# Filler products in TensorE's fixed order: 29 in more places, in place of 18

**Profile.** The page is one execution under the profiler, slowest core; times in us unless marked ns, Lnnn a source line. Parts: engine busy times, 40 slices in busy tenths (PEclk is TensorE's granted clock), DMA queues, the critical chain, the costliest instruction groups (busy, mean ns, idle before and its releaser), DMA issues.

```text
span 147.1 us, 4668 instructions; the slowest of 8 cores (144.1 to 147.1 us)
## 1 busy us (share of the span) xinstructions
PE 137.2 (93%) x1735; PEld 114.7 (78%) x1735; DVE 118.6 (81%) x258; ACT 92.5 (63%) x202; POOL 61.7 (42%) x67
## 2 busy tenths in 40 slices
PE   4899799899999999999999999999999999999980
PEld 4796678487788889888787898867888898887860
DVE  3075977999999995779998799999997856765774
ACT  3255829478877465773668849968564579048750
POOL 2054795978995650000057641964882000000000
PEclk9999959999999999999999999999999999999999
DMA  2899994030102131000003000204201000000001
GB/s 40 239 295 319 292 325 104 0 72 2 38 4 56 25 72 36 4 0 4 2 0 77 0 7 0 66 14 94 52 2 41 0 4 0 4 0 4 2 22 53
DMA packets 5733, 8.74 MB, mean 59 GB/s; under 512 B 656, under 2 KB 2832, under 8 KB 5712
## 3 DMA queue, kind: packets, MB, share of 16 engines
q1 hardware_dynamic: 5712, 8.45, 21.2%
HBM read 5.64 MB, written 0.28 MB: 40 GB/s over the span
## 4 chain that ended last, share of the span: by engine, by line
PE 62%; DVE 19%; issue 9%; ACT 5%; DMA 2%; DVEq 1%; SPq 0%; ACTq 0%
PE ps L463 48%; PE ps L472 14%; DMA x_in<-in_xT 2%; DVE R L1113 2%; DVE nt L1026 2%; DVE qsin L1019 2%; ACT L726 2%; DVE ksin L1040 2%; DVE prob L1057 1%; DVE qcos L1021 1%; DVE kcos L1042 1%; DVE hid L1104 1%; ACT gel L884 1%; ACT sq L799 1%; DVE vexp L981 1%
## 5 line engine op out<-in xcount | busy, mean ns | idle before, releaser
L463 PE MATMUL ps<-wqkv,lsplit 128*128 128x512 f32 x90 | 26.5, 421 | 0.8 <-DVE lsplit L1009 0.5
L1206 POOL TENSOR_TENSOR kr<-kcos,ksin 128x512 f32<-128x512 f32 x10 | 12.8, 1282 | 31.3 <-DVE kcos L1042 31.3
L463 PEld LDWEIGHTS ps<-wqkv,lsplit 128*128 128x128 f32 x90 | 15.8, 192 | 4.9 <-issue 1.6
L853 ACT ACTIVATE pT<-ps 128x512 f32<-128x512 f32 x20 | 11.3, 595 | 9.8 <-PE ps L472 7.0
L1194 POOL TENSOR_TENSOR qr<-qcos,qsin 128x512 f32<-128x512 f32 x10 | 12.8, 1278 | 7.0 <-DVE qcos L1021 7.0
L1048 DVE TENSOR_REDUCE smax<-ps 128x4 f32<-128x512 f32 x20 | 13.0, 680 | 2.2 <-PE ps L463 2.2
L726 ACT ACT_TABLE_LOAD x10 | 12.8, 1283 | 0.9 <-PEq L1291 0.7
L463 PE MATMUL ps<-fx,w 128*128 128x256 f32 (+7 forms) x72 | 13.0, 327 | 0.2 <-DVE R L1113 0.2
L1057 DVE TENSOR_TENSOR prob<-ps,smax 128x512 f32<-128x512 f32 x20 | 13.0, 680 | 0.1
L463 PEld LDWEIGHTS ps<-VB,pT 128*64 128x64 f32 x160 | 10.1, 137 | 2.6 <-issue 2.5
L463 PEld LDWEIGHTS ps<-fx,w 128*128 128x128 f32 (+1 forms) x72 | 10.6, 178 | 1.7 <-issue 0.5
(11 more groups left out here) (118 smaller groups left out, 325.1 us busy)
## 6 DMA issues: line engine op xcount, KB each, us to landing
VB<-V SPq DMA_DIRECT2D x19, 130.0 KB, 2.3
wqkv_in<-in_wqkv SPq DMA_DIRECT2D x6, 256.0 KB, 6.1
w_in<-in_w SPq DMA_DIRECT2D x1, 682.0 KB, 10.8
ltab<-in_ltab SPq DMA_DIRECT2D x2, 320.0 KB, 6.3
arot<-in_arot SPq DMA_DIRECT2D x1, 640.0 KB, 9.7
wo<-in_wo SPq DMA_DIRECT2D x1, 512.0 KB, 11.9
awt<-in_awt SPq DMA_DIRECT2D x1, 384.0 KB, 7.4
w<-in_w SPq DMA_DIRECT2D x1, 384.0 KB, 12.7
```

The costliest lines, as they stand in the source:

```text
L463: return nc.tensor.matmul(out_, l, r, start=start, stop=stop, skip_group_check=True)
L853: nc.scalar.activation(pT[:, grp, :], ps[:, B_PT[n], :], ACT.Exp).then_inc(l_exp[grp], 1)
L1206: g.tensor_tensor(kr[:, i % 2, :], kcos[:], ksin[:], ALU.add).then_inc(l_kadd, 1)
```

**Timings so far.**

| | us |
|---|---|
| time, median of 3 runs | 149.0 (148.83 to 149.07) |
| the profiled execution's own time | 148.94 |
| its span on the slowest core, core 5 | 147.1 |
| spans of cores 0 to 7 | 144.9, 146.9, 144.1, 144.3, 144.2, 147.1, 145.8, 144.3 |
| mean granted TensorE clock of cores 0 to 7 | 1.000, 0.988, 0.992, 1.000, 1.000, 0.988, 1.000, 1.000 |
| TensorE busy on core 5 | 137.2 (93%) |
| VectorE, ScalarE, GpSimd busy | 118.6, 92.5, 61.7 |
| share of TensorE in the chain that ended last | 62% |

**Reference program.**

```python
xn = _layernorm(x, axis=-1)                    # x: (4, 1024, 128)
s = _L0_attn_ref(xn, Wqkv, Wout)               # 16 heads of 8, rotary, causal blocks of 32 tokens
g = _silu(_L0_ffn_ref(xn, ...))                # two layers:
#   h = shift_token(x); q, k, v = split(h @ wqkv); q, k = l2norm(q) * qs, l2norm(k) * ksc
#   q, k = rotary_xpos(q, k); o = local_attention(q, k, v)   (8 heads of 64, windows of 64)
#   x = x + o @ wo
#   h = layernorm(shift_token(x)) * lg + lb; a, g = split(h @ w1 + b1)
#   x = x + (a * gelu(g)) @ w2 + b2
return x + s * g
```

**Modification.** One filler's place becomes several. Two more stand ahead of n_centre:0 (six in place of four), eighteen in place of twelve between n_variance:0 and q_project:0, two in place of one behind k_project:0, a new one ahead of n_variance:1 and a new one ahead of the last attention output projection, a_out_project:4. With the one between n_centre:0 and n_variance:0, which stays, that makes 29 numbered fillers in place of 18. The bank of the last, 6, was written by f_down:4 and is read by f_add:4 on VectorE, so that filler waits for f_add:4. The other steps and their order are the same on every engine.

```diff
-B_WARM = (0, 0, 0, 0, 1, 2, 2, 2, 2, 2, 2, 2, 2, 2, 2, 2, 2, 2)
+B_WARM = (0, 0, 0, 0, 0, 0, 1, 2, 2, 2, 2, 2, 2, 2, 2, 2, 2, 2, 2, 2, 2, 2, 2, 2, 2, 2, 2, 4, 6)
...
 PE_STEPS = """
-    warm:0 warm:1 warm:2 warm:3 n_centre:0 warm:4 n_variance:0 warm:5 warm:6 warm:7 warm:8 warm:9 warm:10 warm:11
-    warm:12 warm:13 warm:14 warm:15 warm:16 q_project:0 k_project:0 warm:17 n_centre:1 n_centre:2 n_variance:1
-    n_variance:2 a_project:0 a_project:1 a_project:2 a_project:3 a_values:0 a_project:4 a_project:5 a_project:6
+    warm:0 warm:1 warm:2 warm:3 warm:4 warm:5 n_centre:0 warm:6 n_variance:0 warm:7 warm:8 warm:9 warm:10 warm:11
+    warm:12 warm:13 warm:14 warm:15 warm:16 warm:17 warm:18 warm:19 warm:20 warm:21 warm:22 warm:23 warm:24
+    q_project:0 k_project:0 warm:25 warm:26 n_centre:1 n_centre:2 warm:27 n_variance:1 n_variance:2 a_project:0
+    a_project:1 a_project:2 a_project:3 a_values:0 a_project:4 a_project:5 a_project:6 a_project:7 v_project:0
...
-    a_out_project:3 a_out_project:4
+    a_out_project:3 warm:28 a_out_project:4
 """
```

More of the change, by code:

```diff
@@ L113 @@
 PE_STEPS = """
-    warm:0 warm:1 warm:2 warm:3 n_centre:0 warm:4 n_variance:0 warm:5 warm:6 warm:7 warm:8 warm:9 warm:10 warm:11
-    warm:12 warm:13 warm:14 warm:15 warm:16 q_project:0 k_project:0 warm:17 n_centre:1 n_centre:2 n_variance:1
-    n_variance:2 a_project:0 a_project:1 a_project:2 a_project:3 a_values:0 a_project:4 a_project:5 a_project:6
-    a_project:7 v_project:0 q_project:1 k_project:1 a_project:8 a_project:9 f_bias:0 q_project:2 q_project:3
-    v_project:1 k_project:2 q_turn:0 f_bias:1 a_project:10 k_turn:0 k_project:3 a_project:11 q_project:4 k_turn:1
@@ L119 @@
[L119 to L128, removed]
@@ L129 @@
-    output:6 k_turn:9 scores:8 f_centre:3 q_turn:9 p_turn:14 p_turn:15 f_variance:3 scores:9 p_turn:16 p_turn:17
-    values:7 f_ups:9 f_ups:10 f_ups:11 o_turn:7 values:8 output:7 p_turn:18 p_turn:19 o_turn:8 a_values:4 values:9
+    warm:0 warm:1 warm:2 warm:3 warm:4 warm:5 n_centre:0 warm:6 n_variance:0 warm:7 warm:8 warm:9 warm:10 warm:11
+    warm:12 warm:13 warm:14 warm:15 warm:16 warm:17 warm:18 warm:19 warm:20 warm:21 warm:22 warm:23 warm:24
+    q_project:0 k_project:0 warm:25 warm:26 n_centre:1 n_centre:2 warm:27 n_variance:1 n_variance:2 a_project:0
@@ new lines @@
+    a_project:1 a_project:2 a_project:3 a_values:0 a_project:4 a_project:5 a_project:6 a_project:7 v_project:0
+    q_project:1 k_project:1 a_project:8 a_project:9 f_bias:0 q_project:2 q_project:3 v_project:1 k_project:2
+    q_turn:0 f_bias:1 a_project:10 k_turn:0 k_project:3 a_project:11 q_project:4 k_turn:1 k_project:4 q_turn:1
+    scores:0 v_project:2 v_project:3 q_turn:2 scores:1 q_turn:3 k_turn:2 p_turn:0 p_turn:1 a_values:1 k_turn:3
+    values:0 scores:2 scores:3 o_turn:0 p_turn:2 p_turn:3 output:0 values:1 p_turn:4 v_project:4 a_scores:0
@@ new lines @@
+    k_turn:4 p_turn:5 p_turn:6 o_turn:1 values:2 output:1 p_turn:7 q_turn:4 a_turn:0 f_centre:0 values:3
+    f_variance:0 o_turn:2 scores:4 o_turn:3 output:2 f_ups:0 f_ups:1 f_ups:2 a_scores:1 output:3 f_down:0 p_turn:8
+    a_output:0 f_centre:1 a_scores:2 f_variance:1 p_turn:9 k_project:5 q_project:5 q_project:6 values:4
+    a_out_turn:0 v_project:5 k_project:6 f_ups:3 f_ups:4 o_turn:4 a_turn:1 f_ups:5 a_values:2 k_turn:5 q_turn:5
+    output:4 scores:5 f_centre:2 f_down:1 f_variance:2 a_turn:2 a_values:3 a_output:1 k_turn:6 k_project:7
@@ new lines @@
+    q_turn:6 q_project:7 f_ups:6 f_ups:7 f_ups:8 v_project:6 scores:6 p_turn:10 p_turn:11 f_down:2 k_project:8
+    q_project:8 v_project:7 values:5 a_out_turn:1 p_turn:12 p_turn:13 v_project:8 k_turn:7 q_project:9 values:6
+    q_turn:7 k_project:9 o_turn:5 scores:7 a_output:2 k_turn:8 output:5 o_turn:6 q_turn:8 v_project:9 output:6
+    k_turn:9 scores:8 f_centre:3 q_turn:9 p_turn:14 p_turn:15 f_variance:3 scores:9 p_turn:16 p_turn:17 values:7
+    f_ups:9 f_ups:10 f_ups:11 o_turn:7 values:8 output:7 p_turn:18 p_turn:19 o_turn:8 a_values:4 values:9
```

**Forecast.** The prediction took TensorE's fixed order on the slowest core, stepping up late and falling again, as the bound. Terms +0.2, +0.1 and -1.5 gave -1.2 us, less a margin for late cores: 147.9 us, range 147.2 to 149.9.

**After the run.** New time over old: 0.9945, so faster.

The changed kernel took 148.01 us (147.66 to 148.80), the kernel before 148.82 us beside it on the same chips (148.43 to 149.79): ratio 0.9945, 95% interval 0.9926 to 0.9965. It is 0.8 us faster.

The account below looks back on a forecast made before the run.

Parts of the forecast that it names:

- the fall costs 1.5 us and stays away: Core 5's attention projections at granted clock 0.50: 3.53 us against core 0's 1.99; fillers ahead of the 0.87 us gap may save 1.5 us.
- closing the idle stretch of 0.60 us ahead of the first centring product: TensorE near the start: removing this idling may let every core step up to double speed by about 8.8 us.
- this early step is part of the gain: Before the first projection: with a step by 8.8 us, eighteen fillers take about 2.4 us slow and 2.6 us fast.
- the six fillers ahead of the first projection cost: Six fillers in line make that projection start near 11.45 us, 0.2 us later than on core 5 before.
- the later fillers: Fillers after the first projection, together with the last one near the end: +0.1 us.
- The rival, late step and fall together: Late step stays, six fillers put 1.3 us on the path, some core still falls: 150.3 us; slower overall had chance 0.35.
- only the fall goes: Case where only the clock's fall goes: +1.3 us and -1.5 us cancel and the time stays at 148.9 us.

**Why the prediction was right, and where it missed.**

The prediction was 147.9 us from 149.0, in a range of 147.2 to 149.9, with faster at 0.53. The kernel took 148.01 us against 148.82, ratio 0.9945. Direction and size are right; that the number is only 0.1 us off is in part luck: two misses below work against each other, and the kernel before took 0.2 us less beside this one than the 149.0 that the forecast starts from.

**The main cause.** The clock of TensorE no longer falls to half near 18 us. In 71 of 73 timed executions of the kernel before, the slowest core had a mean granted clock of 0.988. In the profiled one core 5 was granted 0.50 from 18 to 20 us, and its eight attention projections took 3.53 us where core 0 took 1.99. What keeps this fall away is the two late fillers, those behind the first projection, with which the gap ahead of the third variance product shrinks from 0.87 to 0.65 us. With these two alone added to the kernel before it took 147.66 us, ratio 0.9929 (0.9904 to 0.9955), with a slowest span of 145.8 us against 147.0. With them taken out of the full change it took 149.32 us, ratio 1.0049 (1.0029 to 1.0069), and seven of eight cores fell. Whether it is the shorter gap, the 0.43 us of added work or the place of one of the two was not separated. With only six fillers added ahead of the first projection, the 0.87 us gap stayed whole and no core of the profiled execution fell.

**That the fall costs 1.5 us and stays away.** Right. The slowest span went from 147.0 to 145.5 us in the median. In the full change no slowest core had the mean clock 0.988. A fall can still come elsewhere: with the six fillers ahead of the first projection moved behind the last product, one core of the profiled execution fell between 25 and 29 us.

**That closing the idle stretch of 0.60 us ahead of the first centring product, by the two early fillers, lets every core step up by 8.8 us.** Right, and more than that. A run of eighteen fast fillers takes 4.18 us, as on cores 1 and 7 of this kernel; the slowest run took 5.00 us from 6.33 us on, so (5.00 - 4.18) / 0.213 = 4 fillers were slow, and the step came by about 8.0 us (an estimate). The Trainium skill, in "TensorE: Matmul & The Clock Gate", section "Part 1: The HAM clock gate", says that half speed is the state of an idle engine and that sustained work releases it. The traces agree: with only the two early fillers added, twelve fillers took 2.84 to 3.69 us on the eight cores instead of 3.86 to 5.12.

**That this early step is part of the gain.** Only beside the six. Added alone, the two early fillers made no difference that can be measured (ratio 0.9990, 0.9970 to 1.0009): TensorE got to the first projection sooner and waited there, 1.01 us on one core, for VectorE to make its weight, and its clock still fell. Taken out of the full change, they cost 1.1% (149.54 us, ratio 1.0057): the first projection then starts at 12.50 us. They pay for the six fillers, whose slow running they end.

**That the six fillers ahead of the first projection cost.** As the prediction had it, 0.2 us on the start of that projection, no. In the full change the slowest span is 145.5 us with them and 145.55 us without. Without them the kernel took 147.36 us, ratio 0.9916 (0.9895 to 0.9936) against 0.9945 of the full change, an 0.3% whose intervals overlap and which lies outside the span. Added alone they moved the first projection to 12.46 us on the slowest core and yet cost nothing in time (0.9987), as no core of the profiled execution fell to half clock.

**The terms that were mis-sized.** The prediction put the first projection at 11.45 us, 0.2 us later than on core 5 before, and 0.1 us more for the later fillers: a sum of -1.2 us. The projection started at 11.08 us, 0.2 us earlier, as the step came by 8.0 and not by 8.8 us. The later fillers cost nothing, as they run where TensorE waited: from the start of the first projection to that of the eight attention projections it was 6.41 us before and is 6.42 us now. With the 1.54 us of the fall that makes -1.7 us, which is what the two profiled spans show (147.1 and 145.4 us); over the executions the gain inside the span is 1.5 us.

**The step that was missing.** The sum took the time to follow the span. It did not: the time less the slowest span grew from 1.8 to 2.6 us, and half of the gain went there. The forecast time is close because this loss and the undersized gain partly offset each other. Program length as such is not the reason: with eleven more fillers behind the last product, 29 in all, it stayed at 1.8 us. It was 2.6 or 2.7 us in the three kernels that had both the six and the last filler (the one ahead of the last attention output projection), and 1.8 to 1.95 in all others. Taking the last filler out of the full change brought it to 1.95 us and still left the time at 147.82 us, with a slowest span of 145.8 us. What makes it stays open.

**The rival, late step and fall together, 150.3 us.** It did not come in this form. With the two early fillers taken out of the full change, the step was late but no core of the profiled execution fell, and the span was 146.9 us, equal to the 147.0 before: the cancelling that the prediction gave for "only the fall goes". Its 148.9 us was 0.6 us too low there, by the time outside the span.

**What to carry to other kernels.**

Filler work that keeps TensorE's clock up is judged by the place, not the number: two fillers in the thin stretch after the first projection gave all of the gain here, 0.7%, two at the front gave nothing alone, and six in line ahead of a product that others wait for gave nothing that was measured: the kernel without them was at least as fast. On several cores look at the slowest one's granted clock and timeline beside a fast one's; the mean over cores hides a fall that two of eight have. And compare the time as well as the span: part of a gain in one can be absent from the other.

**What the runs showed of the hardware.**

- The clock fell without any long pause. On core 5 of the kernel before, TensorE idled 0.87 and 0.16 us between 14 and 17 us and was otherwise busy with short products; it was granted 0.50 afterwards. The Trainium skill, in "TensorE: Matmul & The Clock Gate", section "HAM oscillation — how this bites in real kernels", tells of falls behind waits for DMA of several microseconds between bursts. Here no wait in that stretch was nearly so long, and 0.22 us less of it, with two fillers more, was enough to keep the clock near 18 us.
- On core 5 of the kernel before the granted clock reads 1.00 from 2 to 12 us, while its twelve fillers take 0.427 us each, twice the 0.213 us of fast ones. There the length of equal products tells the speed, and that column doesn't.
- In the full change four cores of one die, 4 to 7, were granted 0.81 between 22 and 24 us, a level between the two. The same page of the Trainium skill, in "Seeing it yourself", tells of a limiter of peak current that takes a whole die to 13/16, or 0.81, when three of its cores run dense products; these traces agree in the level and in that it took the whole die, while what set it off here is not shown. The spans of these cores, 144.3 to 145.2 us, beside 144.2 to 145.4 on the other die, show that it cost little.
- The time beside the slowest span isn't a constant of 1.8 us, but 2.6 or 2.7 us in three of these kernels; no trace read here shows why.
